# The centre point's part of the output as further contraction rows of a fused point-cloud attention kernel

**Trace summary.** One profiled execution on the slowest core, in us unless ns is written; L12 is line 12 of the kernel. 1 busy time (PEld: TensorE's weight loads), 2 busy tenths in 40 slices (PEclk: granted clock), 3 DMA queues, 4 the chain that ended last, 5 costly groups with the idle time before them and its releaser, 6 DMA issues.

```text
span 652.6 us, 15775 instructions
## 1 busy us (share of the span) xinstructions
PE 505.8 (78%) x5154; PEld 317.2 (49%) x5154; DVE 561.5 (86%) x1860; ACT 347.9 (53%) x741; POOL 383.1 (59%) x453
## 2 busy tenths in 40 slices
PE   1867874668769777887887799999786878787967
PEld 1622330344435544443565555567454455555746
DVE  6886799869998879999987999999799689999761
ACT  7459895834655535443555464555344463654142
POOL 9230793255558768455875766776575878665000
PEclk9989996867998969899998889999898889999788
DMA  3101622213643540120054556616415311111000
GB/s 80 26 1 40 162 70 57 59 53 105 242 180 114 108 63 23 39 58 15 18 127 110 158 180 186 190 50 150 96 47 181 108 42 32 38 33 29 5 0 33
DMA packets 45353, 53.95 MB, mean 83 GB/s; under 512 B 8032, under 2 KB 34984, under 8 KB 45248
## 3 DMA queue, kind: packets, MB, share of 16 engines
q1 hardware_dynamic: 36108, 46.68, 25.8%
q10 hardware_dynamic: 8320, 6.19, 3.1%
q0 software_dynamic: 848, 0.11, 0.2%
HBM read 29.74 MB, written 15.56 MB: 69 GB/s over the span
## 4 chain that ended last, share of the span: by engine, by line
POOL 39%; issue 22%; DVE 14%; PE 10%; DMA 8%; SPq 3%; ACT 2%; POOLq 0%; ACTq 0%; DVEq 0%
POOL xq L653 20%; POOL at L671 16%; DMA value_scratch<-cen 6%; DVE arena L1388 4%; DVE arena L1409 2%; PE bank L992 2%; PE bank L1159 2%; SPq L411 2%; PE bank L1171 2%; PE bank L1137 1%; ACT cen L758 1%; POOL arena L688 1%; PE bank L999 1%; DMA arena<-split_scratch 1%; PE bank L1129 1%
## 5 line engine op out<-in xcount | busy, mean ns | idle before, releaser
L671 POOL TENSOR_TENSOR at<-ex,rs 120x336 f32<-120x336 f32 x172 | 130.7, 760 | 152.9 <-DVE rs L1537 152.9
L653 POOL TENSOR_TENSOR xq<-arena 128x480 f16<-128x480 f32 x172 | 182.5, 1062 | 25.7 <-ACT arena L741 20.3
L868 ACT ACTIVATE ex<-bank 120x336 f32<-120x336 f32 x172 | 77.6, 451 | 168.6 <-POOL at L671 124.1
L1159 PE MATMUL bank<-ident,at 120*84 120x120 f32 x688 | 111.2, 288 | 49.0 <-POOL at L671 47.4
L1518 DVE TENSOR_REDUCE mx<-bank 120x16 f32<-120x336 f32 x172 | 84.5, 491 | 44.5 <-PE bank L1137 44.2
L876 ACT COPY atT<-bank 84x480 f32<-84x480 f32 x172 | 95.3, 554 | 47.3 <-PE bank L1159 46.6
L1159 PEld LDWEIGHTS bank<-ident,at 120*84 120x84 f32 x688 | 70.5, 129 | 84.8 <-POOL at L671 73.7
L1171 PE MATMUL bank<-atT,val 84*32 84x120 f32 (+1 forms) x1376 | 96.7, 295 | 9.8 <-ACT atT L876 4.6
L1137 PE MATMUL bank<-arena,xq 128*128 128x84 f16 x1376 | 91.9, 215 | 14.4 <-POOL xq L653 5.5
L1137 PEld LDWEIGHTS bank<-arena,xq 128*128 128x128 f16 x1376 | 79.1, 105 | 32.1 <-POOL xq L653 14.7
L1530 DVE TENSOR_REDUCE sm<-ex 120x16 f32<-120x336 f32 x172 | 84.6, 492 | 0.0
(11 more groups left out here) (201 smaller groups left out, 690.7 us busy)
## 6 DMA issues: line engine op xcount, KB each, us to landing
perm_scratch<-arena SPq DMA_DIRECT2D x16, 512.0 KB, 3.4
arena<-perm_scratch SPq DMA_DIRECT2D x16, 512.0 KB, 6.0
val<-value_scratch SPq DMA_DIRECT2D x86, 84.0 KB
arena<-split_scratch SPq DMA_DIRECT2D x8, 512.0 KB, 5.1
val<-value_scratch SPq DMA_DIRECT2D x86, 42.0 KB
arena<-arena SPq DMA_DIRECT2D x48, 66.0 KB
value_scratch<-fT ACTq DMA_DIRECT2D x11, 256.0 KB, 4.9
value_scratch<-cen ACTq DMA_DIRECT2D x11, 256.0 KB, 5.2
```

The source lines that it names most:

```text
L653: ins = g.tensor_tensor(out, src, cen, ALU.subtract)
L671: g.tensor_tensor(by_head(at[0:ROWS, k, :]), by_head(ex[0:ROWS, k, :]), spread(heads(rs[0:ROWS, k, :]), SPAN), ALU.mult).then_inc(S["a_rea ...
L868: nc.scalar.activation(ex[0:ROWS, k, :], bank[k][0:ROWS, 0:BH * COLS], ACT.Exp, scale=HEAD_SCALE)\
L1159: ins = nc.tensor.transpose(bank[2 + k][0:COLS, ROWS * b:ROWS * b + ROWS], at[0:ROWS, k, COLS * b:COLS * b + COLS], ident[0:ROWS, 0:ROWS])
```

**Starting point.**

| what | value |
|---|---|
| time, median of 3 runs | 656.72 us (649.7 to 659.23) |
| the profiled execution | 654.41 us, span 652.6 us |
| VectorE (DVE) busy | 561.5 us, 86% of the span |
| TensorE (PE) busy, modelled ends | 505.8 us, 78% |
| GpSimd (POOL) busy | 383.1 us, 59% |
| ScalarE (ACT) busy | 347.9 us, 53% |
| chain that ended last, by engine | POOL 39%, issue 22%, DVE 14%, PE 10%, DMA 8% |
| mean granted TensorE clock | 0.916 |

**Task.**

```python
center = feats[:, :, None, :]
gf = concatenate([broadcast_to(center, (B, N, k, C)), neigh - center], axis=-1)
...
attn = softmax(einsum('bihd,bjhd->bhij', qh, qh) / sqrt(headdim), axis=-1)
out = einsum('bhij,bjhd->bihd', attn, qh).reshape(B * N, k, total)
fused = out @ W_lin.T + b_lin
...
h1 = einsum('oc,bnkc->bonk', W_conv1, g1)
h1 = lrelu(instance_norm(h1, (2, 3)))
feats1 = h1.max(axis=-1)
```

**Change tried.** z is no longer kept in SBUF and added. It is computed transposed (points on the partitions), with the bias brought in by a matmul with a row of ones, copied to `zT`, and stored as a fifth group of rows beside the four heads' value rows. The window read back then has 5 x 21 = 105 rows. `atT` gets 21 constant rows that pick, for every output row, its own centre point (12 of them used, the others zero), written once at the start. `output_add` is gone, and the statistics and the maximum read the products' PSUM bank; the products of a step wait for the maximum of two steps before.

```diff
+        "c_points": np.tile(np.pad(ind, ((0, SPAN - G), (0, 0))), (1, BH)).astype(np.float32),
+        "c_zero": np.zeros((16, BH * max(OUTS)), np.float32),
...
-        value_dram = [nc.dram_tensor(f"value_scratch{q}", (HEADS, SW, BH * OUTS[PASSES[q][1]]), F32, kind="Internal").ap()
+        value_dram = [nc.dram_tensor(f"value_scratch{q}", (HEADS + 1, SW, BH * OUTS[PASSES[q][1]]), F32, kind="Internal").ap()
...
-        z = sb("z", [128, 2, 2, NPAD], F32)
+        zT = sb("zT", [128, 2, 512], F32)
...
-        atT = sb("atT", [COLS, 2, BH * ROWS], F32)
+        atT = sb("atT", [COLS + SPAN, 2, BH * ROWS], F32)
-        val = sb("val", [COLS, SLOTS, BH * 64], F32)
-        ys = sb("ys", [128, 2, 2 * ROWS], F32)
+        val = sb("val", [COLS + SPAN, SLOTS, BH * 64], F32)
...
+        def z_rounds(q, g):
+
+            return sum(l >= g for _, l in PASSES[:q])
...
             def window_in(p, t):
...
+                if t == 0:
+                    if p == 0:
+                        sp.wait_ge(S["z_pad"], 16 * len(PASSES))
+                    for g in range(PASSES[p][1] + 1):
+                        sp.wait_ge(S[f"z_out{g}"], 16 * z_rounds(p + 1, g))
...
+            for k in range(2):
+                pool.dma_start(atT[COLS:COLS + SPAN, k, :], d["c_points"]).then_inc(S["masks"], 16)
+            for q in range(len(PASSES)):
+                w = BH * OUTS[PASSES[q][1]]
+                pool.dma_start(value_dram[q][HEADS, N:N + 16, :], d["c_zero"][:, 0:w]).then_inc(S["z_pad"], 16)
...
                 def z_out(g):
                     act.wait_ge(S["z_psum"], Z_BEFORE[q] + g + 1)
-                    past(act, q, "ys_done")
-                    nc.scalar.activation(z[:, par, g, 0:N], bank[7][:, :], ACT.Identity, bias=bias[l][:, 0:1])\
-                        .then_inc(S["z_ready"], 1)
+                    if z_rounds(q, g):
+                        act.wait_ge(S[f"z_out{g}"], 16 * z_rounds(q, g))
+                    nc.scalar.copy(zT[:, g, :], bank[7][:, :]).then_inc(S["z_ready"], 1)
+                    act.wait_ge(S["z_ready"], Z_BEFORE[q] + g + 1)
+                    tiles = NT // (l + 1)
+                    rows = value_dram[q][HEADS, 128 * tiles * g:128 * tiles * (g + 1), :]
+                    nc.scalar.dma_start(rows.rearrange("(a p) c -> p a c", p=128),
+                                        zT[:, g, :].rearrange("p (a c) -> p a c", a=tiles)).then_inc(S[f"z_out{g}"], 16)
...
-                nc.scalar.copy(atT[:, k, :], bank[2 + k][0:COLS, 0:BH * ROWS]).then_inc(S["aT_sb"], 1)
+                nc.scalar.copy(atT[0:COLS, k, :], bank[2 + k][0:COLS, 0:BH * ROWS]).then_inc(S["aT_sb"], 1)
...
                 def centre(g, part):
-                    w = slice(128 * g, 128 * g + 128)
+
+                    tiles, w = NT // (l + 1), BH * OUTS[l]
                     if part == 0:
-                        nc.tensor.matmul(bank[7][:, :], wcen[l][:, w], cen32[:, :], start=True, stop=False)
-                    else:
-                        nc.tensor.matmul(bank[7][:, :], wdif[l][:, w], F, start=False, stop=True).then_inc(S["z_psum"], 1)
+                        nc.tensor.matmul(bank[7][:, :], ones[:, :], window(bias[l][:, :], 0, [[0, 4], [1, 128]]),
+                                         start=True, stop=False, skip_group_check=True)
+                    for i in range(tiles):
+                        n = slice(128 * (tiles * g + i), 128 * (tiles * g + i) + 128)
+                        f, weights = ((cen32[:, n], wcen[l]), (F[:, n], wdif[l]))[part]
+                        ins = nc.tensor.matmul(bank[7][:, w * i:w * i + w], f, weights[:, :], start=False, stop=part == 1,
+                                               skip_group_check=True)
+                    if part == 1:
+                        ins.then_inc(S["z_psum"], 1)
...
             def products(p, t, k):
...
-                freed(pe, s, "ys_done")
+                freed(pe, s, "ymax_done")
...
-            def output_add(p, t, k):
-
-                l, par = PASSES[p][1], p % 2
-                s, w = STEPS * p + t, ROWS * (l + 1)
-                dve.wait_ge(S["y_psum"], s + 1)
-                if t == 0:
-                    dve.wait_ge(S["z_ready"], Z_BEFORE[p + 1])
-                freed(dve, s, "ymax_done")
-                v.tensor_tensor(by_point(ys[:, k, 0:w], l), by_point(bank[Y_BANK[k]][:, 0:w], l),
-                                window(z[:, par, 0, :], G * t, [[NPAD, l + 1], [1, G], [0, K]]), ALU.add)\
-                    .then_inc(S["ys_done"], 1)
-
             def output_stats(p, t, k):
-                dve.wait_ge(S["ys_done"], STEPS * p + t + 1)
+                dve.wait_ge(S["y_psum"], STEPS * p + t + 1)
                 real = LAST_ROWS if t == STEPS - 1 else ROWS
                 for g in range(PASSES[p][1] + 1):
-                    v.bn_stats(bst[:, g, bass.ds(t, 1), :], ys[:, k, ROWS * g:ROWS * g + real])
+                    v.bn_stats(bst[:, g, bass.ds(t, 1), :], bank[Y_BANK[k]][:, ROWS * g:ROWS * g + real])
...
-                v.tensor_reduce(ymax_of(p)[:, :, bass.ds(G * t, G)], by_point(ys[:, k, 0:ROWS * (l + 1)], l),
+                v.tensor_reduce(ymax_of(p)[:, :, bass.ds(G * t, G)], by_point(bank[Y_BANK[k]][:, 0:ROWS * (l + 1)], l),
                                 AX.X, ALU.max).then_inc(S["ymax_done"], 1)
...
             def step(p, t, k):
...
-                behind(output_add, p, t - 5, 1 - k)
```

More of the change, by code:

```diff
@@ L136, in build @@
         wdif = [sb(f"wdif{l}", [128, BH * OUTS[l]], F32) for l in range(2)]
-        bias = [sb(f"bias{l}", [128, 1], F32) for l in range(2)]
+        bias = [sb(f"bias{l}", [1, 128], F32) for l in range(2)]
+        ones = sb("ones", [1, 128], F32)
         eps_col = sb("eps_col", [128, 1], F32)
@@ L167, in build @@
         at = sb("at", [128, 2, BH * COLS], F32)
-        atT = sb("atT", [COLS, 2, BH * ROWS], F32)
+        atT = sb("atT", [COLS + SPAN, 2, BH * ROWS], F32)
         wlin = [at[0:64, l, 0:256] for l in range(2)]
         wconvT = [atT[0:64, l, 0:128] for l in range(2)]
-        val = sb("val", [COLS, SLOTS, BH * 64], F32)
-        ys = sb("ys", [128, 2, 2 * ROWS], F32)
+        val = sb("val", [COLS + SPAN, SLOTS, BH * 64], F32)
+        chunk_words = sb("chunk_words", [128, 192], F32)
         SET = 2 * BH * HEADS * SW + 2 * BH * SW + 2 * BH * NPAD
@@ L219, in build @@
         scales = sb("scales", [128, 6], F32)
-        chunks = ys[:, 0, 0:128].bitcast(BF16).rearrange("p (c j) -> p c j", c=4)
-        chunks_h = ys[:, 0, 128:192].bitcast(BF16).rearrange("p (c j) -> p c j", c=4)
+        chunks = chunk_words[:, 0:128].bitcast(BF16).rearrange("p (c j) -> p c j", c=4)
+        chunks_h = chunk_words[:, 128:192].bitcast(BF16).rearrange("p (c j) -> p c j", c=4)
         split_rows = ex[0:2 * B * NT, :, :].rearrange("p a b -> p (a b)")[:, 0:256].rearrange("p (a n) -> p a n", a=2)
@@ L268, in build @@
             "x_main edge_done x_ready sc_ready mx_done shifted lowered e_ready sum_done r_ready a_ready aT_psum aT_sb "
-            "y_psum ys_done ymax_done "
+            "y_psum ymax_done z_pad z_out0 z_out1 "
             "var_ready std_ready "
@@ L500, in replica_in @@
                     features_ready(sp, u, l)
-                    sp.wait_ge(S["zeroed"], 2 + q % 2)
+                    sp.wait_ge(S["zeroed"], 1 + q % 2)
                     past(sp, q, "x_ready")
@@ L606, in _ @@
             g.memset(xq[:, :, BH * ROWS:], 0.0)
-            g.memset(z[:, :, :, N:NPAD], 0.0).then_inc(S["zeroed"], 1)
+            for k in range(2):
[3 more added lines that the diff above has]
+                pool.dma_start(value_dram[q][HEADS, N:N + 16, :], d["c_zero"][:, 0:w]).then_inc(S["z_pad"], 16)
             pool.wait_ge(S["consts"], 16 * 3)
@@ L729, in sorted_out @@
                     if b == 0:
-                        act.wait_ge(S["zeroed"], 2 + par)
+                        act.wait_ge(S["zeroed"], 1 + par)
                         past(act, q, "x_ready")
@@ L831, in _ @@
                     nc.scalar.mul(wdif[l][r, O * b:O * b + O], bank[1][r, 64:64 + O], -1.0)
-                nc.scalar.copy(bias[l][:, :], bank[1][:, 128:129]).then_inc(S["fold_taken"], 1)
+                nc.scalar.copy(bias[l][:, :], bank[1][0:1, 128:256]).then_inc(S["fold_taken"], 1)
                 if l == 0:
@@ L1074, in _ @@
                                              wconvT[l][:, 0:O], start=(slot == 0), stop=(slot == M - 1))
-                nc.tensor.matmul(bank[1][:, 128:129], wconvT[l], blin[l][:, :], start=True, stop=True)\
+                nc.tensor.matmul(bank[1][0:1, 128:256], blin[l][:, :], wconvT[l], start=True, stop=True)\
                     .then_inc(S["folded"], 1)
@@ L1117, in _ @@
             pe.wait_ge(S["act_counted"], CMP)
-            pe.wait_ge(S["masks"], 16 * 3)
+            pe.wait_ge(S["masks"], 16 * 5)
             for j in range(3, PREP):
@@ L1219, in _ @@
             v.memset(zero_col[:, :], 0.0)
+            v.memset(ones[:, :], 1.0)
```

**Forecast.** VectorE was taken to set the pace through most of the main loop; of at most 44 us for the add, 18 + 8 = 26 us counted, less about 2 us for new work: 656.7 to 632 us, range 617 to 646 us.

**After the run.** The edit saved 1.0% of the run time.

The changed kernel takes 647.76 us (median of 20 runs, 643.91 to 653.2) against 655.28 us before (median of 20 runs): ratio 0.990, 95% interval 0.9877 to 0.9923. That is 7.5 us or 1% less, where 24 to 25 us were forecast, and it lies above the forecast range.

The account below looks back on a forecast made before the run.

Parts of the forecast that it names:

- the 26 us that were forecast for it: Share of the add's 44 us upper bound counted as on the path in the main loop: 18 + 8 = 26 us.
- all the new work: Added bias matmul, six stores of centre rows, larger value loads and four-piece centre products: give back about 2 us.
- VectorE sets the pace in quiet steps of 64 outputs: Main loop, passes with 64 outputs: VectorE's instructions stand back to back, the add begins again 2.37 us later.
- the distance from its own start to the start of the reciprocal: Gain per step from removing VectorE's add: 0.32 us with 64 outputs, an estimated 0.19 us with 32.
- 27 us: Upper bound for the add in passes with 64 outputs, 86 x 0.32; two thirds counted, 18 us.
- the 16 us: Upper bound for the add in passes with 32 outputs, 86 x 0.19; half counted, 8 us.
- Reading PSUM costs nothing: VectorE's statistics and maximum now read PSUM at no cost: score maximum from PSUM 491 ns, exponential sum from SBUF 492.
- The 21 further contraction rows are free for the products: TensorE's product matmuls keep their number and width despite 21 further contraction rows.
- The strongest way to slower: Larger value loads delay products in two DMA-hindered stretches of about 33 us; rest at GpSimd's pace: 672 us; slower 0.04.

**Why the prediction was right in direction and wrong in size.**

The main cause: most of the removed add had stood in a wait that VectorE has anyway for its own previous result, so taking it away was worth 15.5 us and not the 26 us that were forecast for it, and the matmul that brings in the bias gave back 5.6 us of it, where 2 us were forecast for all the new work. Leaving out the add alone, with nothing in its place, took the kernel from 656.6 to 641.1 us (ratio 0.9729, 0.964 to 0.9817). Taking the bias matmul out of the changed kernel took it from 647.8 to 642.2 us (ratios to the kernel before 0.990, 0.9877 to 0.9923, and 0.9805, 0.974 to 0.9871). What an add is worth in a quiet step, one in which VectorE waits for no other engine, is read from the traces of four kernels; how this adds up over the loop is in part argued, and some 3 us of the 15.5 us, as of the 7.5 us of the whole change, go with a higher granted TensorE clock (0.924 against 0.911 on average; an estimate from how time and clock go together among runs of one kernel). No run separates that part.

Point by point:

- VectorE sets the pace in quiet steps of 64 outputs, 2.37 us: right. That step fell to 2.20 us.
- The add gives back the distance from its own start to the start of the reciprocal, 0.32 us, and 0.19 us with 32 outputs: this is the step that failed. The reciprocal reads the sum that ran ahead of the add. With the add between them it started 0.72 us after the sum, without it 0.52 us after; an instruction that doesn't need the sum follows it after 0.41 us. So 0.20 us went there, small losses elsewhere left 0.17 us for the step, and 86 such steps would bring 15 us, not 27 us. In the profiled executions the loop's two passes with 64 outputs gave 8.6 us; not half of their steps were quiet (34 of 85 took 2.36 to 2.38 us before). With 32 outputs 0.05 us was left in the shortest quiet steps (1.94 to 1.89 us), and 0.03 us in most sorting steps (2.95 to 2.92 us), where the add stood between the maximum and the subtraction that needs it. The counter-test bears it out: the kernel before with its add moved to the head of the step, outside that wait, took 664.8 us, 8.2 us more, with quiet steps of 2.50 us; a part of this may be that the add then waited for its products, 6.7 us in all instead of 1.5 us.
- Two thirds of the 27 us and half of the 16 us lie on the path, 26 us: too much. With the add alone left out 15.5 us was measured, and its interval ends at 24 us. In the profiled executions the passes with 64 outputs gave 8.6 us and those with 32 gave 6.2 us, about a third of the 27 us and of the 16 us each. The step prices (0.17 us with 64 outputs, 0.03 to 0.05 us with 32) times all steps make 18 us; that the total came near this is in part luck, since the passes with 64 outputs gave less than their 15 us and those with 32 more than their 3 to 4 us.
- The new work gives back about 2 us: too little, and this was worked out from no row. It gave back 6.6 us by the medians (641.1 us with the add left out and nothing in its place, 647.8 us changed). One row of ones against 512 bias columns holds TensorE for 1.05 us, and it stood between a step's products and the next scores, for which VectorE waits. Five steps of the profiled execution lost 4.3 us to four such matmuls. What is left of the 6.6 us, 1 us by the medians, for the six stores, the larger loads and the head is within the runs' scatter; it was not taken apart.
- Reading PSUM costs nothing: nearly right. The statistics went from 267 to 269 ns, the maxima over the neighbours from 322 to 328 ns.
- The 21 further contraction rows are free for the products: right, 295 ns before and 294 ns after.
- The strongest way to slower, value loads a quarter larger holding up the products in the two stretches with much DMA, so that each becomes a quarter longer: not seen. The steps of the first stretch (323 to 356 us) took 33.8 us before and 33.0 us after, those of the second (432 to 466 us) 39.6 and 36.0 us.

The Trainium skill, "VectorE: DVE Perf Modes", section "The DRAIN you can't avoid", says that the next VectorE instruction does not start until the pipe is empty, but that one which is not held starts earlier, and that a semaphore between two instructions cost nothing extra where it was measured. The trace agrees with the exception: an instruction that doesn't need the sum starts 0.41 us after it, before its 0.49 us are over. It disagrees on the semaphore: the reciprocal, which waits on the sum's, starts 0.52 us after the sum. If that wait cost nothing, the add would have been worth its full 0.31 us; 0.11 us of each quiet step tells the two apart.

Could more be had by filling the wait again? Moving the changed kernel's statistics into it brought the undelayed steps of 64 outputs to 2.08 us, yet the kernel took 649.9 us, within the scatter of the changed one: VectorE then waited 14.5 us more ahead of the maxima, nearly all of it for the scores.

**What to carry to other kernels.**

To price an instruction on an in-order engine, measure from the start of the instruction ahead of it to the start of the one behind it, and ask whether these two depend on each other; if they do, the instruction between them is partly free. When work is moved from one engine to another, look at where in the other's order it lands: one matmul of 1 us in front of the scores cost its full length in the third pass (steps of 3.70 and 4.20 us where they took 2.66 and 3.15 us without it), although TensorE was busy for only 78% of the span. Once the pacing engine is only some tenths of a microsecond ahead of the next limit, further savings on it turn into waits. And count how many steps are really at the engine's pace before multiplying by all of them.

**What the runs showed of the hardware that was not expected.**

- On VectorE an instruction that must wait for the result ahead of it starts 0.11 us later than one that needn't (0.52 against 0.41 us behind a sum over 120x336 values; in the sorting steps, behind a maximum over as many, 0.47 against 0.36 us).
- A matmul with a single contraction row is not cheap: 1x128 against 1x512 in f32 held TensorE for 1.05 us at a granted clock of 1.00, about as long as the centre product of 128 contraction rows over 512 columns (1.13 us).
- VectorE's comparisons of 16-bit values in SBUF became slower where the first of four overlapped a GpSimd instruction for long: with 0.17 us of overlap (the kernel before) it took 0.34 us, as without any, with 0.21 us (the changed kernel) 0.36 us, with 0.34 us (the statistics moved) 0.49 us. So it never ended less than 0.14 us behind the GpSimd instruction. The Trainium skill, "SBUF — State Buffer", section "Who interferes with whom", says that VectorE's two-port modes and GpSimd lock each other out of a shared pair of ports; the traces agree in direction, 0.13 us more for 0.13 us more of overlap.
